# Reordering the router and mixing work between groups, with one division moved to ScalarE

## The chip, the cores and the metric

One NeuronCore of a Trainium2 chip runs the whole kernel. The metric is device time in microseconds (us) for one launch, as the median of three runs. The views of the profile come from one profiled execution, with a time and a span of its own.

## The reference, cut to what matters

```python
def cond(u, log_dt, C, log_A_real, A_imag, D, length):     # u: (128, 64, 1024)
    K = 2.0 * einsum('hn,hnl->hl', Ct, exp(P)).real         # one causal filter of 1024 taps per channel
    y = irfft(rfft(u, 2L) * rfft(K, 2L))[..., :L]           # causal convolution, channel by channel
    y = y + u * D[:, None]
    return y * (arange(L)[None, :] < length[:, None])       # mask by the length of each batch row

def ffn(hidden):                                            # tokens of width 1024
    logits = flat @ router_weight.T + router_bias           # 64 experts
    scores = softmax(logits)
    topk_w, topk_idx = top_k(scores, 8)                     # kept scores, not normalised again
    w_dense = scatter(topk_w, topk_idx)
    return flat * topk_w.sum(-1) + w_dense @ expert_bias

out = x + ffn(cond(x, ...))                                 # x: batch 128, channels 64, length 1024
```

A token of the second part is one batch row of one channel, 1024 samples wide, so there are 128 x 64 tokens.

## The kernel before, in words

The 64 channels are worked in 32 groups of two. For a group `g`, TensorE convolves both channels with Toeplitz tiles of the filters (tiles `toe`, `toe_f`, `toe_g`, read back from a DRAM scratch array `filters`), each product in three terms of a high part and a low part (`u_hi`, `u_lo`). VectorE masks the sums from PSUM into `zs`. TensorE then forms the router logits of the group, the logits are turned so that tokens lie on partitions, VectorE finds the eight largest, ScalarE takes exponentials, VectorE keeps the eight and divides by the sum, TensorE turns the weights back, and they are split into a high and a low half. Two products use them: the sum of the weights for each token (`weight_sums`) and the mix of the expert biases (`bias`). VectorE multiplies `zs` by the one (`scale`) and adds the other (`mix`), GpSimd adds `x` (`residual`), and SyncE stores the group.

The groups overlap. While group `g` is convolved, the router work is that of `g-1`, and the mixing is that of `g-2`. Each engine has a function `group(g, it, k)` which is its order for one group, written out by hand. `run` writes groups 0 to 3 and the last ones out, and loops over turns of four groups between them; `k` is the place in the turn. Once in a turn the tables for the next eight filters are made: `phases` (GpSimd) and two steps of `reduce_phases` (VectorE) at `k` = 0, three steps more at `k` = 1, `tables` (ScalarE) and `make_tables` (VectorE) at `k` = 2. All waits are on semaphores, and each engine works strictly in its order.

Names that the prediction uses, with their lines: on TensorE `logits` (L1109), `tokens` (the turning of the logits, L1118), `weights` (the turning of the weights, L1128), `weight_sums` (L1139), `bias` (L1152, L1154), `middle`, `odds` and `evens` (the three parts of the second channel's convolution, L1075), `filters_of` (L1029) and `convolve` (L1064). On VectorE `add_logits` (L806), `top` (L814 to L819), `weigh` (L825 to L833), `low_weights` (L840), `scale` (L847), `mix` (L856), `split` (L770), `split_pairs` (L777), `masked` (L798), `masked_odds` (L783), `masked_evens` (L789), `split_filter` (L764) and `reduce_phases` (L607 to L611). On ScalarE the exponentials (L536), `copy_middle` (L468), `split_pairs` (L462), `round_filter` (L490) and the copy of the weights (L520). On GpSimd `phases` (L351 to L359), `residual` (L367) and `add_pairs` (L375).

SyncE issues all DMAs. For each group it writes the filters of group `g+1` after `split_filter`, loads `toe`, `toe_f` and `toe_g` once that write is finished, stores group `g-3` (L313), loads `xs` (L316), and then `us` for a later group. There are four buffers `zs`, so `masked(g, ..., 0, 0)` waits until the store of group `g-4` has landed (L796).

Of the kernel before, what the change touches and what calls it, by code (L numbers as in the profile page):

```python
# [33 lines left out]
P = 128  # L34
# [31 lines left out]
def build(nc, x, x_rev, lens, modes, d_skip, router, router_bias, expert_bias, steps, offsets, l_index,  # L66
          identity, out):
    ctx = ExitStack()
    with ctx:
# [261 lines left out]
        def _(pool):  # L331
# [87 lines left out]
            def group(g, it, k):  # L419
                if k == 0 and there(g + UNROLL):  # L420
                    phases(it + 1)
                if there(g - 2):
                    residual(g - 2, it, k - 2, 0)
                if paired(g + 1):
                    add_pairs(g + 1, it + (k + 1) // UNROLL, (k + 1) % UNROLL)
                if there(g - 2):
                    residual(g - 2, it, k - 2, 1)
# [20 lines left out]
        def _(act):  # L448
# [21 lines left out]

            def sines(nb, c0=0, c1=HB, done=tab_dve, made=tab_act):

                act.wait_ge(done, STEPS * nb + 5)
                nc.scalar.activation(sn[:, c0:c1, :], ph[:, c0:c1, :], ACT.Sin, scale=TWO_PI).then_inc(made, 1)
# [39 lines left out]
            def group(g, it, k):  # L514
                if there(g - 2):

                    act.wait_ge(weight_mm, g - 1)
                    if not (isinstance(g, int) and g == 2):
                        act.wait_ge(bias_mm, 2 * (g - 2))
                    nc.scalar.activation(weight_t[:, :], weight_p, ACT.Copy).then_inc(weight_hi_ready, 1)  # L520
# [7 lines left out]
                if paired(g):  # L528
                    copy_middle(g)
                if k == 2 and there(g + UNROLL - k):  # L530
                    tables(it + 1)
                if there(g - 1):

                    act.wait_ge(max_step, 3 * g)
                    for j in range(2):
                        ins = nc.scalar.activation(escore[:, j, :], token[:, j, :], ACT.Exp,  # L536
                                                   bias=neg_max[:, j:j + 1], accum_out=esum[:, j:j + 1])
                    ins.then_inc(exp_done, 1)
                if paired(g + 1):
                    split_pairs(g + 1)  # L540
                if there(g + 2):
                    round_filter(g + 2)

# [32 lines left out]
        def _(dve):  # L576
# [246 lines left out]
            def weigh(g):  # L823
                dve.wait_ge(exp_done, g + 1)
                nc.vector.reciprocal(rsum[:, :], esum[:, :]).then_inc(kept_step, 1)  # L825

                dve.wait_ge(drop_done, g + 1)
                nc.vector.scalar_tensor_tensor(kept[:, :, :], dropped[:, :, :], LOWEST, escore[:, :, :],
                                               ALU.is_equal, ALU.mult).then_inc(kept_step, 1)
                dve.wait_ge(kept_step, 2 * g + 2)  # L830
                if not (isinstance(g, int) and g == 0):
                    dve.wait_ge(weight_mm, g)
                nc.vector.tensor_tensor(weight2[:, :, :, :], kept[:, :, :].unsqueeze(2).broadcast_to([P, 2, 2, E]),  # L833
                                        rsum[:, :].unsqueeze(2).unsqueeze(3).broadcast_to([P, 2, 2, E]), ALU.mult)\
                  .then_inc(weights_ready, 1)
# [42 lines left out]
            def last_weigh(j):  # L878

                dve.wait_ge(exp_done, G + j)  # L880
# [51 lines left out]
            def group(g, it, k):  # L932
                tables_next = there(g + UNROLL - k)
                if there(g - 2):
                    low_weights(g - 2)
# [7 lines left out]
                if isinstance(g, int) and g == 0:  # L943
                    dve.wait_ge(expert_hi_ready, 1)
                    nc.vector.tensor_tensor(ebt_lo[:, :], ebt[:, :], ebt_hi[:, :].bitcast(F32), ALU.subtract)\
                      .then_inc(expert_lo_ready, 1)
                if there(g - 2):
                    scale(g - 2, k - 2, 0)
                    mix(g - 2, k - 2, 0)
                    scale(g - 2, k - 2, 1)  # L950
# [3 lines left out]
                if there(g - 1):  # L954
                    add_logits(g - 1)
                    top(g - 1)
                if there(g - 2):
                    mix(g - 2, k - 2, 1)
                if there(g - 1):
                    weigh(g - 1)  # L960
# [8 lines left out]
                if tables_next and k == 1:  # L969
                    reduce_phases(it + 1, 0, HB, *steady, steps=(2, 3, 4))  # L970
# [8 lines left out]
            low_weights(G - 3)  # L979
# [34 lines left out]
        def _(pe):  # L1014
# [153 lines left out]
            def group(g, it, k):  # L1168
# [5 lines left out]
                if there(g - 2):  # L1174
                    weight_sums(g - 2)
                    bias(g - 2, 0)
                if paired(g):
                    middle(g, it, k)
                convolve(g, it, k, 0, 1)
                if there(g - 1):  # L1180
                    tokens(g - 1)
# [6 lines left out]
                if there(g + 2):  # L1188
                    filters_of(g + 2, it, k + 2)
                if paired(g):  # L1190
# [3 lines left out]
                if there(g - 1):  # L1194
                    weights(g - 1)
# [139 lines left out]
```

## Time and profile before

| | before |
|---|---|
| median of three runs | 666.83 us (666.25 to 668.11) |
| profiled execution, its time | 666.35 us |
| profiled execution, its span | 664.5 us |
| TensorE busy | 588.4 us, 89% of the span |
| VectorE busy | 546.5 us, 82% |
| GpSimd busy | 258.5 us, 39% |
| ScalarE busy | 186.9 us, 28% |
| bytes moved by DMA | 186.15 MB |

In the rows PE is TensorE, DVE VectorE, ACT ScalarE, POOL GpSimd and SPq the queue of SyncE. The span is what the profiler saw between the first and the last instruction; 1.85 us of the execution's time lie outside it. Busy time of TensorE is that of matmuls whose ends are modelled, so it can hold some waiting of its own.

### The profile page before, as it was taken

Reading aid. Unit: us, or ns where it says so; the run is one execution under the profiler, and the core shown is the slowest. Engines: PE = TensorE matmul, PEld = TensorE weight load, DVE = VectorE, ACT = ScalarE, POOL = GpSimd, SP = SyncE. Lnnn points to the kernel's source line nnn. Section 1 sums busy time; section 2 is a strip of 40 time slices with the busy share of each in tenths; the row PEclk is TensorE's granted clock in tenths of the full one; section 3 lists DMA queues with packets and bytes.
Section 4 is the critical chain, followed back from the end, with each engine's and each line's share of the span. In section 5 each row is a group of like instructions: output and inputs, shape, how many; then the busy total and the mean of one; then the engine's idle time right before and its main releaser. Section 6 shows DMA issues by size and latency. Waiting matters only on the chain.

```text
span 664.5 us, 11006 instructions
## 1 busy us (share of the span) xinstructions
PE 588.4 (89%) x3675; PEld 496.6 (75%) x3675; DVE 546.5 (82%) x971; ACT 186.9 (28%) x364; POOL 258.5 (39%) x148
## 2 busy tenths in 40 slices
PE   0689989989999899998999899998999989999996
PEld 0577778767887677787777778777788867888884
DVE  7795888987788897887898887889778889887775
ACT  4123322224122332214222232222521243222110
POOL 2260238223472317432373332831356322233224
PEclk9898999989999899998999999998999989999998
DMA  5468768879787779877788977887988778898853
GB/s 203 125 234 293 260 227 289 324 292 344 274 288 279 286 287 339 314 289 270 258 320 301 342 286 251 292 296 294 328 305 297 278 263 305 311 341 285 313 194 129
DMA packets 69513, 186.15 MB, mean 280 GB/s; under 512 B 8692, under 2 KB 40436, under 8 KB 57332
## 3 DMA queue, kind: packets, MB, share of 16 engines
q1 hardware_dynamic: 69492, 185.89, 77.7%
q8 instruction: 11, 0.18, 0.1%
q14 instruction: 10, 0.08, 0.0%
HBM read 151.14 MB, written 34.73 MB: 280 GB/s over the span
## 4 chain that ended last, share of the span: by engine, by line
PE 45%; DVE 27%; issue 13%; DMA 7%; ACT 3%; POOL 1%; SPq 1%; DVEq 1%; ACTq 0%
PE y L1064 20%; PE bank_t L1109 9%; PE y L1075 8%; DMA out_dram<-zs 5%; DVE weight L833 5%; PE bias_p L1152 2%; DVE zs L856 2%; PE bias_p L1154 2%; DVE dropped L819 2%; DVE zs L783 2%; DVE token L806 2%; DVE zs L798 2%; PE bank_s L1139 1%; DVE zs L789 1%; DVE top L814 1%
## 5 line engine op out<-in xcount | busy, mean ns | idle before, releaser
L367 POOL TENSOR_TENSOR zs<-zs,xs 128x1024 f32<-128x1024 f32 x62 | 149.1, 2405 | 365.7 <-DVE zs L856 355.3
L1064 PE MATMUL y<-u_hi,toe 128*128 128x512 f32 (+3 forms) x768 | 209.8, 348 | 3.4 <-DMA toe<-filters 2.1
L1064 PEld LDWEIGHTS y<-u_hi,toe 128*128 128x128 f32 x768 | 135.7, 190 | 16.9 <-DMA toe<-filters 3.3
L1064 PE MATMUL y<-u_lo,toe 128*128 128x512 f32 (+3 forms) x384 | 132.9, 355 | 0.0
L1075 PE MATMUL y<-u_hi,toe_g 128*128 128x512 f32 x480 | 119.2, 321 | 0.0
L798 DVE TENSOR_TENSOR zs<-y,mask 128x512 f32<-128x512 f32 x68 | 46.8, 690 | 67.5 <-PE y L1064 66.1
L1075 PEld LDWEIGHTS y<-u_hi,toe_g 128*128 128x128 f32 x480 | 85.6, 188 | 7.7
L1109 PE MATMUL bank_t<-zs,rwt 128*64 128x256 f32 x496 | 68.5, 423 | 19.4 <-DVE weight_t L840 17.2
L1064 PEld LDWEIGHTS y<-u_lo,toe 128*128 128x128 f32 x384 | 72.8, 190 | 8.0
L770 DVE TENSOR_TENSOR u_lo<-us,u_hi 128x2048 fp32r<-128x2048 f32 x32 | 78.6, 2457 | 0.0
L1075 PE MATMUL y<-u_lo,toe_g 128*128 128x512 f32 x240 | 77.4, 322 | 0.0
L856 DVE TENSOR_TENSOR zs<-zs,bias_p 128x1024 f32<-128x1024 f32 x62 | 75.4, 1215 | 1.2
L847 DVE TENSOR_TENSOR zs<-zs,bank_s 128x1024 f32<-128x1024 f32 x62 | 75.1, 1211 | 0.6 <-PE bank_s L1139 0.5
L833 DVE TENSOR_TENSOR weight<-kept,rsum 128x256 f32<-128x256 f32 x31 | 73.1, 2357 | 1.1
L1109 PEld LDWEIGHTS bank_t<-zs,rwt 128*64 128x64 f32 x496 | 38.9, 147 | 44.3 <-DVE zs L789 22.4
L1152 PE MATMUL bias_p<-weight_t,ebt_hi 128*128 128x256 f32 x248 | 65.4, 296 | 0.1
L536 ACT ACTIVATE escore<-token,neg_max 128x64 f32<-128x64 f32 x62 | 21.1, 341 | 153.9 <-DVE neg_max L816 153.9
L1154 PE MATMUL bias_p<-weight_t,ebt_lo 128*128 128x256 f32 x248 | 62.0, 283 | 0.0
L454 ACT ACTIVATE u_hi<-us 128x2048 fp32r<-128x2048 f32 x32 | 60.9, 1904 | 0.0
L1075 PE MATMUL y<-s_hi,toe_f 128*128 128x512 f32 (+1 forms) x240 | 58.4, 316 | 0.0
L1152 PEld LDWEIGHTS bias_p<-weight_t,ebt_hi 128*128 128x128 f32 x248 | 48.6, 196 | 0.9 <-DVE zs L856 0.4
L1154 PEld LDWEIGHTS bias_p<-weight_t,ebt_lo 128*128 128x128 f32 x248 | 48.2, 194 | 0.0
(154 smaller groups left out, 774.0 us busy)
## 6 DMA issues: line engine op xcount, KB each, us to landing
us<-in_x_rev SPq DMA_DIRECT2D x32, 1024.0 KB, 12.4
toe_g<-filters SPq DMA_DIRECT2D x32, 1024.0 KB, 8.9
xs<-in_x SPq DMA_DIRECT2D x32, 1024.0 KB, 12.9
toe<-filters SPq DMA_DIRECT2D x31, 1024.0 KB, 5.4
out_dram<-zs SPq DMA_DIRECT2D x31, 1024.0 KB, 10.8
toe_f<-filters SPq DMA_DIRECT2D x60, 256.0 KB, 6.5
filters<-k_parts SPq DMA_DIRECT2D x32, 34.0 KB
out_dram<-zs SPq DMA_DIRECT2D x2, 512.0 KB, 2.9
```

The costliest lines, as they stand in the source:

```text
L367: nc.gpsimd.tensor_tensor(zs[k % 4][:, cs, :, :], zs[k % 4][:, cs, :, :], xs[k % 2][:, cs, :, :], ALU.add).then_inc(final, 1)
L454: nc.scalar.activation(u_hi[k % 2][:, :, :, :], us[k % 2][:, :, :, :], ACT.Copy)\
L770: nc.vector.tensor_tensor(u_lo[k % 2][:, :, :, :], us[k % 2][:, :, :, :], u_hi[k % 2][:, :, :, :].bitcast(F32), ALU.subtract)\
L798: nc.vector.tensor_tensor(zs[k][:, cs, j, :], y[j][:, cs, :], mask[:, cs, :], ALU.mult)\
L833: nc.vector.tensor_tensor(weight2[:, :, :, :], kept[:, :, :].unsqueeze(2).broadcast_to([P, 2, 2, E]), rsum[:, :].unsqueeze(2).unsqueeze(3) ...
L847: nc.vector.tensor_tensor(zv, zv, wsum_p.unsqueeze(1).broadcast_to([P, HALF, 2 * B]), ALU.mult)\
L856: nc.vector.tensor_tensor(zv, zv, bias_p[:, :, :, :].rearrange("p t q n -> p q t n"), ALU.add)\
L1064: ins = nc.tensor.matmul(y[j][:, lo:hi, :], tiles[k % 2][:, part, d * P:(d + 1) * P], u[:, lo - d:hi - d, j, :], start=(n == 0), stop=(n = ...
L1075: ins = nc.tensor.matmul(into[:, d:HALF, :], tile(part, d), moving[:, 0:HALF - d, :], start=first and n == 0, stop=n == len(work) - 1, ski ...
L1109: ins = nc.tensor.matmul(logit_p[odd * E:(odd + 1) * E, :], rwt[:, 2 * q + odd, :], zs[k % 4][:, 2 * q + odd, :, :], start=(q == 0), stop= ...
L1152: nc.tensor.matmul(bias_p[:, odd, q, :], ebt_hi[:, cols], weight_t[:, :], start=True, stop=False)
L1154: ins = nc.tensor.matmul(bias_p[:, odd, q, :], ebt_lo[:, cols], weight_t[:, :], start=False, stop=True)
```

## The change: what it does

On TensorE, `tokens(g-1)` moves ahead of `middle`, and `weights(g-1)` ahead of `evens`. On VectorE, `add_logits` and `top` of `g-1` move ahead of the first `scale` of `g-2`, `weigh` ahead of the first `mix`; the last part of `weigh`, the product of the kept scores with the reciprocal of their sum (L833), is taken out and done by ScalarE as two activations (`scale_weights`). `low_weights(g-1)` now stands in group `g`, ahead of `masked_evens(g)`, where `low_weights(g-2)` stood at the start of the group. The three table steps of `k` = 1 on VectorE (`reduce_phases` steps 2 to 4) move from the end of that group to a place ahead of `add_logits`, and `tables` moves on ScalarE from `k` = 2 to `k` = 1. GpSimd gets two waits: `phases` waits for `split(g+1)`, and at `k` = 2 the first `residual` waits for `make_tables`.

```diff
 # GpSimd, group
                 if k == 0 and there(g + UNROLL):
+                    pool.wait_ge(u_lo_ready, g + 2)
                     phases(it + 1)
+                if k == 2 and there(g + UNROLL - k):
+                    pool.wait_ge(tab_dve, STEPS * it + 2 * STEPS)
                 if there(g - 2):
                     residual(g - 2, it, k - 2, 0)
...
 # ScalarE
+            def scale_weights(g):
+                act.wait_ge(kept_step, 2 * g + 2)
+                if not (isinstance(g, int) and g == 0):
+                    act.wait_ge(weight_mm, g)
+                for j in range(2):
+                    ins = nc.scalar.activation(weight2[:, j, :, :], kept[:, j, :].unsqueeze(1).broadcast_to([P, 2, E]),
+                                               ACT.Copy, scale=rsum[:, j:j + 1])
+                ins.then_inc(weights_ready, 1)
...
 # VectorE, weigh
+                if not (isinstance(g, int) and g == 0):
+                    dve.wait_ge(weights_ready, g)
                 dve.wait_ge(exp_done, g + 1)
                 nc.vector.reciprocal(rsum[:, :], esum[:, :]).then_inc(kept_step, 1)
...
-                dve.wait_ge(kept_step, 2 * g + 2)
-                if not (isinstance(g, int) and g == 0):
-                    dve.wait_ge(weight_mm, g)
-                nc.vector.tensor_tensor(weight2[:, :, :, :], kept[:, :, :].unsqueeze(2).broadcast_to([P, 2, 2, E]),
-                                        rsum[:, :].unsqueeze(2).unsqueeze(3).broadcast_to([P, 2, 2, E]), ALU.mult)\
-                  .then_inc(weights_ready, 1)
...
 # TensorE, group
+                if there(g - 1):
+                    tokens(g - 1)
                 if paired(g):
                     middle(g, it, k)
                 convolve(g, it, k, 0, 1)
-                if there(g - 1):
-                    tokens(g - 1)
...
+                if there(g - 1):
+                    weights(g - 1)
                 if paired(g):
                     evens(g, k)
                 else:
                     convolve(g, it, k, 1, 1)
-                if there(g - 1):
-                    weights(g - 1)
```

The next rows are the order of instructions of one group on ScalarE, in the groups written out behind the loop, in the kernel before. `u_hi` is the high half of the input, `y` the copy of the middle product, `s_hi` the high half of the pairs, `k_parts` that of the filters.

```order
L520 ACTIVATE weight_t<-bank_t 128x256
L454 ACTIVATE u_hi<-us 128x2048
L526 ACTIVATE logit_t<-bank_t,rbias 128x256
L468 ACTIVATE y<-y 128x512
L536 ACTIVATE escore,esum<-token,neg_max 128x64 x2
L462 ACTIVATE s_hi<-pairs 128x512
L490 ACTIVATE k_parts<-bank_s 34x2x64
```

The same place on ScalarE in the changed kernel (its line numbers are its own).

```order
L459 ACTIVATE u_hi<-us 128x2048
L535 ACTIVATE logit_t<-bank_t,rbias 128x256
L541 ACTIVATE escore,esum<-token,neg_max 128x64 x2
L473 ACTIVATE y<-y 128x512
L482 ACTIVATE weight<-kept,rsum 128x128 x2
L467 ACTIVATE s_hi<-pairs 128x512
L505 ACTIVATE k_parts<-bank_s 34x2x64
L559 ACTIVATE weight_t<-bank_t 128x256
```

The exponentials moved ahead of the copy of `y`, the division came in behind it, and the copy of the weights went from the start of the next group to the end of this one, behind `s_hi`, which waits for GpSimd's `add_pairs`.

The next rows are VectorE's order in the kernel before, from `split` to the end of the same group.

```order
L770 TENSOR_TENSOR u_lo<-us,u_hi 128x2048
L847 TENSOR_TENSOR zs<-zs,bank_s 128x1024
L856 TENSOR_TENSOR zs<-zs,bias_p 128x1024
L847 TENSOR_TENSOR zs<-zs,bank_s 128x1024
L798 TENSOR_TENSOR zs<-y,mask 128x4x128
L806 TENSOR_REDUCE token<-bank_t 128x128
L814 MAX top<-token 128x8 x2
L816 TENSOR_SCALAR neg_max<-top 128x2
L819 MATCH_REPLACE dropped<-top,token 128x64 x2
L856 TENSOR_TENSOR zs<-zs,bias_p 128x1024
L825 RECIPROCAL rsum<-esum 128x2
L828 SCALAR_TENSOR_TENSOR kept<-dropped,escore 128x128
```

The same stretch of VectorE in the changed kernel, from behind `split`.

```order
L823 TENSOR_REDUCE token<-bank_t 128x128
L831 MAX top<-token 128x8 x2
L833 TENSOR_SCALAR neg_max<-top 128x2
L836 MATCH_REPLACE dropped<-top,token 128x64 x2
L861 TENSOR_TENSOR zs<-zs,bank_s 128x1024
L845 RECIPROCAL rsum<-esum 128x2
L848 SCALAR_TENSOR_TENSOR kept<-dropped,escore 128x128
L870 TENSOR_TENSOR zs<-zs,bias_p 128x1024
L861 TENSOR_TENSOR zs<-zs,bank_s 128x1024
L815 TENSOR_TENSOR zs<-y,mask 128x4x128
L870 TENSOR_TENSOR zs<-zs,bias_p 128x1024
L800 TENSOR_TENSOR zs<-y,mask 128x4x128
```

The tokens, the eight largest and the kept scores now stand ahead of all mixing but one `scale`, and the product `weight<-kept,rsum` (L833 before) is gone from this engine.

## Rows read from the trace of the kernel before

**Rows 1.** Waits of TensorE: who waited for whom, us in total, times, longest.

```profile
PE bank_t L1128 <- DVE weight L833: 26.7, 29, 2.5
...
PE bank_t L1109 <- DVE weight_t L840: 17.2, 13, 1.8
```

**Rows 2.** Timeline of TensorE: start, length, line, operation, [idle before, releaser].

```profile
67.40 1.95 PE L1109 MATMUL bank_t<-zs,rwt 128*64 128x256 f32 x16 [1.05 <-DVE weight_t L840]
...
144.88 3.17 PE L1109 MATMUL bank_t<-zs,rwt 128*64 128x256 f32 x16 [1.81 <-DVE weight_t L840]
...
320.18 0.44 PE L1128 MATMUL bank_t<-ident,weight 128*128 128x128 f32 x2 [1.49 <-DVE weight L833]
...
322.50 1.95 PE L1109 MATMUL bank_t<-zs,rwt 128*64 128x256 f32 x16
...
325.55 0.39 PE L1075 MATMUL y<-s_hi,toe_f 128*128 128x512 f32 x1
...
335.20 0.41 PE L1029 MATMUL bank_s<-tab_v,tab_w 128*34 128x64 f32 x4
...
338.35 0.44 PE L1128 MATMUL bank_t<-ident,weight 128*128 128x128 f32 x2 [0.67 <-DVE weight L833]
...
537.15 2.91 PE L1109 MATMUL bank_t<-zs,rwt 128*64 128x256 f32 x16 [1.81 <-DVE weight_t L840]
...
612.24 1.95 PE L1109 MATMUL bank_t<-zs,rwt 128*64 128x256 f32 x16
```

**Rows 3.** Line L833: count, shortest, median and longest duration in ns.

```profile
L833 DVE TENSOR_TENSOR weight<-kept,rsum x31: 424/2495/2516, 62.7 to 638.2; 128x256 f32<-128x256 f32 x31
```

**Rows 4.** Timeline of VectorE, one instruction of line L833.

```profile
317.66 2.47 DVE L833 TENSOR_TENSOR weight<-kept,rsum 128x256 f32<-128x256 f32 x1
```

**Rows 5.** Timeline of GpSimd.

```profile
317.44 2.40 POOL L367 TENSOR_TENSOR zs<-zs,xs 128x1024 f32<-128x1024 f32 x1 [5.66 <-DVE zs L856]
...
330.57 1.29 POOL L375 TENSOR_TENSOR pairs<-us 128x512 f32<-128x512 f32 x1
...
337.97 1.65 POOL L351 TENSOR_TENSOR ph<-turn_hi,st 128x768 f32<-128x768 f32 x1
...
343.24 3.30 POOL L359 TENSOR_TENSOR dec<-decay,st 128x640 f32<-128x640 f32 x1
```

**Rows 6.** Two stretches: length, busy time by engine, TensorE's clock, DMA share, GB/s.

```profile
297.60:320.20 22.60, 19.30 (x114) 16.10 (x114) 19.11 (x34) 8.75 (x14) 6.07 (x3) 0.92 0.83 312
...
591.90:610.00 18.10, 17.42 (x114) 14.86 (x114) 14.76 (x25) 4.69 (x10) 6.01 (x3) 1.00 0.86 312
```

**Rows 7.** Timeline of VectorE, from the turned logits to the next mix.

```profile
332.91 0.41 DVE L806 TENSOR_REDUCE token<-bank_t 128x128 f32<-128x256 f32 x1
...
334.29 1.21 DVE L856 TENSOR_TENSOR zs<-zs,bias_p 128x1024 f32<-128x1024 f32 x1
```

**Rows 8.** Groups of ScalarE by line: count, busy us, mean ns, idle before.

```profile
L536 ACT ACTIVATE escore<-token,neg_max 128x64 f32<-128x64 f32 x62 | 21.1, 341 | 153.9 <-DVE neg_max L816 153.9
L462 ACT ACTIVATE s_hi<-pairs 128x512 fp32r<-128x512 f32 x30 | 18.5, 615 | 10.4 <-POOL pairs L375 10.4
...
L520 ACT ACTIVATE weight_t<-bank_t 128x256 fp32r<-128x256 f32 x30 | 11.1, 370 | 5.2 <-PE bank_t L1128 4.5
```

**Rows 9.** Timeline of VectorE, the first step of `reduce_phases` in two turns.

```profile
45.16 1.60 DVE L607 TENSOR_SCALAR ph_int<-ph 128x768 f32<-128x768 f32 x1 [0.47 <-POOL ph L356]
...
279.02 0.54 DVE L607 TENSOR_SCALAR ph_int<-ph 128x768 f32<-128x768 f32 x1
```

**Rows 10.** Timeline of SyncE's queue: two filter writes and the store between them.

```profile
595.21 0.28 SPq L271 DMA_DIRECT2D filters<-k_parts  x1
...
600.27 0.62 SPq L313 DMA_DIRECT2D out_dram<-zs  x1
...
613.70 0.28 SPq L271 DMA_DIRECT2D filters<-k_parts  x1
```

**Rows 11.** Timeline of VectorE, the first `masked` behind that store.

```profile
612.79 0.69 DVE L798 TENSOR_TENSOR zs<-y,mask 128x512 f32<-128x512 f32 x1 [0.42 <-DMA out_dram<-zs]
```

More of the change, by code:

```diff
@@ L514, in group @@
             def group(g, it, k):
[L515 to L520, printed above, removed]
                 if there(g + 1):
@@ L527, in group @@
                       .then_inc(logit_t_ready, 1)
[L528 to L531, printed above, removed]
                 if there(g - 1):
@@ L538, in group @@
                     ins.then_inc(exp_done, 1)
+                if paired(g):
+                    copy_middle(g)
+                if there(g - 1):
+                    scale_weights(g - 1)
+                if k == 1 and there(g + UNROLL - k):
+                    tables(it + 1)
                 if paired(g + 1):
@@ L542, in group @@
                     round_filter(g + 2)
+                if there(g - 1) and there(g + 1):
+                    act.wait_ge(weight_mm, g)
+                    if not (isinstance(g, int) and g == 1):
+                        act.wait_ge(bias_mm, 2 * (g - 1))
+                    nc.scalar.activation(weight_t[:, :], weight_p, ACT.Copy).then_inc(weight_hi_ready, 1)
             run(act, group, G)
@@ L878, in last_weigh @@
             def last_weigh(j):
+                if j == 0:
+                    dve.wait_ge(weights_ready, G - 1)
                 dve.wait_ge(exp_done, G + j)
@@ L933, in group @@
                 tables_next = there(g + UNROLL - k)
-                if there(g - 2):
-                    low_weights(g - 2)
                 if paired(g):
@@ L946, in group @@
                       .then_inc(expert_lo_ready, 1)
+                if tables_next and k == 1:
+                    reduce_phases(it + 1, 0, HB, *steady, steps=(2, 3, 4))
+                if there(g - 1):
+                    add_logits(g - 1)
+                    top(g - 1)
                 if there(g - 2):
                     scale(g - 2, k - 2, 0)
+                if there(g - 1):
+                    weigh(g - 1)
+                if there(g - 2):
                     mix(g - 2, k - 2, 0)
@@ L953, in group @@
                 masked(g, it, k, 0, 1)
-                if there(g - 1):
-                    add_logits(g - 1)
-                    top(g - 1)
                 if there(g - 2):
                     mix(g - 2, k - 2, 1)
-                if there(g - 1):
-                    weigh(g - 1)
                 if paired(g):
@@ L968, in group @@
                     reduce_phases(it + 1, 0, HB, *steady, steps=(0, 1))
-                if tables_next and k == 1:
-                    reduce_phases(it + 1, 0, HB, *steady, steps=(2, 3, 4))
+                if there(g - 1):
+                    low_weights(g - 1)
                 if paired(g):
@@ L978, in _ @@
             last = (G - 1, G // UNROLL - 1, UNROLL - 1)
-            low_weights(G - 3)
             scale(G - 3, UNROLL - 3, 0)
@@ L1176, in group @@
                     bias(g - 2, 0)
+                if there(g - 1):
+                    tokens(g - 1)
                 if paired(g):
@@ L1179, in group @@
                 convolve(g, it, k, 0, 1)
-                if there(g - 1):
-                    tokens(g - 1)
                 if there(g - 2):
@@ L1189, in group @@
                     filters_of(g + 2, it, k + 2)
+                if there(g - 1):
+                    weights(g - 1)
                 if paired(g):
@@ L1193, in group @@
                     convolve(g, it, k, 1, 1)
-                if there(g - 1):
-                    weights(g - 1)
             run(pe, group, G - 1)
```

## The prediction

> **What bounds the kernel now.** I read first who waits for whom on TensorE, since it is the busiest engine. Two waits stand out [rows 1]: `weights` (L1128) waits for the product L833 on VectorE, 26.7 us in 29 groups, and `logits` (L1109) waits for `low_weights` (L840), 17.2 us in 13 groups. The reader is to see that both belong to one chain, the kept weights on their way through VectorE, and that they come at the end of a group, where TensorE has nothing else to do.
>
> Then the timeline, for the price of a group without them [rows 2]. From the end of the wait at 320.18 to the next `logits` at 322.50 are 2.32 us with no stop; from there to `weights` at 338.35 are 15.85 us, of which 0.67 are the wait. So a group costs 2.32 + 15.85 - 0.67 = 17.50 us of TensorE. From `logits` at 144.88 to 537.15 there are 20 groups, five turns: 392.27 us, 78.45 a turn, 19.61 a group. A turn of four clean groups would be 70.0. The 8.45 us between are those waits, and a price behind them: in the `k` = 2 group the granted clock is 0.92 of the 2.4 GHz level over the stretch, in a later group 1.00, and for 114 matmuls in each TensorE is busy 19.30 us against 17.42 [rows 6]. That slow stretch begins behind the longest stops (1.49 to 1.81 us in rows 2).
>
> Why is VectorE late? L833 has 256 elements a partition and takes 2.50 us in the median, but 0.42 at its shortest [rows 3]. One of them starts at 317.66 and ends at 320.13; GpSimd's `residual`, which the `mix` just ahead of it released, runs from 317.44 to 319.84 [rows 4, 5]. Both operands of L833 lie in SBUF, as both of `residual`'s do. So it stands still for some 2.05 us until GpSimd's instruction ends, and `weights` waits behind it.
>
> **The parts, with u as us behind the start of `logits`.** Rows 2 give `middle` at u = 3.05 (325.55), `filters_of` at 12.70 (335.20), and the next `logits` at 17.50 in a clean group.
>
> *Tokens and weights earlier.* `tokens` moves to u = 3.05. From `add_logits` to the instruction behind `top` are 1.38 us (332.91 to 334.29) [rows 7], so from 3.3 to 4.7; the exponentials, two of 0.34 [rows 8], run beside `scale`, which I take as long as `mix`, 1.21 [rows 7]. The kept scores are then there at about u = 6.4, ScalarE's two activations, as long as two exponentials, at 7.1. `weights` now needs them at 13.1, so 6 us are in hand; even three table steps ahead of `add_logits` at `k` = 1, each at the 1.60 of the longest in rows 9, are covered. L833's 2.50 us leave VectorE, and both waits of rows 1 go. If that cover were gone, `weights` would wait as before, in the middle of the group. The division adds 0.7 us to ScalarE, busy 28%, ahead of its wait for `add_pairs`: it costs nothing.
>
> *Low weights earlier, and the new wait.* `low_weights(g-1)` now stands ahead of `masked_evens(g)`, for which the next `logits` waits. It needs ScalarE's copy, which is queued behind `split_pairs` and so behind GpSimd's `add_pairs`. Between the end of `add_pairs` and the end of `masked_evens` lie `split_pairs` 0.62, a filter copy like an exponential 0.34, the copy 0.37 [rows 8], `low_weights` like `add_logits` 0.41 [rows 7] and a mask of 0.69 [rows 11]: 2.4 us. So `add_pairs` is harmless up to u = 15.1; behind that each us costs TensorE one. In a plain group `mix` ends at about 7.7, `residual` takes 2.40, `add_pairs` 1.29 [rows 5]: 11.4. At `k` = 2 `residual` now waits for `make_tables` too, six steps, which at the 0.54 of a table step [rows 9] are 3.2 us: 14.6. At `k` = 0 `phases` takes up to 8.6 us (337.97 to 346.54) [rows 5], from the end of `split`, which stands ahead of `add_logits` and so ends by 3.3: 11.9, then 3.7 more, 15.6. One group of four may lose 0.5.
>
> *Table steps against GpSimd.* At `k` = 0 the steps 0 and 1 on VectorE now meet the second `residual`, which before was over. Such a step took 0.54 us alone and 1.60 in the first turn [rows 9]. They start at about 13.5, behind the mask of 0.69 that follows `odds` at 12.70. Two at 1.60 end at 16.7, `low_weights` and `masked_evens` (1.1) at 17.8: 0.3 us of stop. Waiting out a whole `residual` (2.05 as in L833) and then another as well ends at 20.9: 3.4 us. I take 1.0, nearer to the rows on this instruction; the lateness of `add_pairs` is in the same wait and not counted again. The Trainium skill says (SBUF — State Buffer, Who interferes with whom) that of two such instructions the second to start stands still for all of the first. By that rule the dear end holds. L833 in rows 4 agrees with it.
>
> *Transfers.* The stores and loads go round once a group: filter write, tile loads, store, then `masked` waits for a store, then the next write. Where TensorE's groups came every 18.1 us, the DMA engines were 0.86 busy [rows 6], and there was once a stop: write at 595.21, store issued at 600.27, `masked` at 612.79 after 0.42 us of waiting for a store, next write at 613.70 [rows 10, 11]. That round took 18.49 us, more than the clean 17.50. It was one stop in the last three such groups, so part of it is jitter. A turn is bounded by 71.0 (TensorE, with the 1.0 above) and 4 x 18.49 = 74.0 (every round like that one). I take 72.0, nearer to the lower end, since a turn of rounds at 18.1, 72.4, hardly stopped.
>
> *Sum.* From 67.40 to 612.24 are 28 groups, 544.84 us [rows 2]. Five turns fall from 392.27 to 360.0. The first four groups, 77.48 (67.40 to 144.88), become 72.0, and the last four, 75.09 (537.15 to 612.24), where no tables are made, 71.0. Together 503.0, 41.8 less. I count nothing for the start and the tail (a wait of 1.05 goes at 67.40, the division's way through ScalarE is a little longer at the end; 1.5 either way). The profiled execution of 666.35 (span 664.5) becomes 624.5; the median shown is 0.5 above it, so 625.
>
> **The rivals.**
>
> *Clean.* Neither the collision nor the transfers bind: seven turns of 70.0 are 490, 54.8 less, 612. For it: GpSimd is idle for most of the time, and the loads have several us in hand. Against it: the round of 18.49.
>
> *Transfers bind.* Each round takes 18.49: 7 x 74.0 = 518, 26.8 less, 640. The stop that shows it is `masked` waiting for `out_dram`, and TensorE's `weight_sums` waiting for `split_filter` behind it. For it: the 0.86 and the one stop. Against it: that stop was 0.42.
>
> *Collisions at the dear end.* By the mechanism of L833, a turn is 70 + 3.4 + 1.0 for six turns, and 71 for the last: 517, 27.4 less, 639. The page on SBUF named above is this rule.
>
> *The change does not do what it says.* The 2.05 us of standing pass to the next VectorE instruction with two SBUF operands, `s_lo` or `u_lo`, ahead of `logits`. At 1.5 a group of 28, the gain is all but gone: 41.8 - 42 = 0, 666; half of that, 645. Against it: the second `mix` runs beside `odds` and should end near u = 12.1, the second `residual` 2.40 later at 14.5, and `s_lo` comes behind `masked_evens`, near 16.
>
> *Slower.* `add_pairs` late in every group, as set out above: from u = 15.1 each us costs one, and from 16.6 in all 28 groups (28 x 1.5 = 42) the gain is eaten; at 17.2 the time is 683. My plain group has it at 11.4, so it needs 5 us that no row shows.
>
> **How the numbers follow.** Forecast (617 to 633) 0.47; clean (609 to 617) 0.2; transfers 0.14; dear collisions 0.09; the change not doing what it says 0.06, half of it below 666 by enough; slower 0.04. The range from 610 to 641 leaves out the last two and the edges of the others. A measurement of this kernel tells 0.3% (2 us) from no change. Faster 0.94, same 0.02, slower 0.04.
>
> **What would show it.** L1128 should have no wait for VectorE, L1109 none for `low_weights`, and no line like L833 should be in VectorE's list. A turn between `logits` starts should be near 72, and the granted clock 1.00 in all four groups. The wait left should be `logits` behind `masked_evens` in the `k` = 1 group, with a table step of 1.6 us or more before it. Waits of `masked` for `out_dram` over 20 us in all would make the transfers the bound; waits of ScalarE for `add_pairs` in each group would make the prediction wrong.

## The result and the profile after

The changed kernel takes 633.11 us in the median of 4 runs (631.38 to 635.42), against 666.54 of the kernel before in the same session: the ratio is 0.9504, with a 95% interval from 0.946 to 0.9548. The sign and most of the size came as forecast; the time is 8 us above the 625. The profiled execution took 635.42 us (span 633.2).

Four waits of the changed kernel, from the list over all engines (engine, line, whom it waited for; us in total, times, longest):

```profile
ACT s_hi L467 <- POOL pairs L375: 133.3, 29, 11.1
...
DVE zs L815 <- DMA out_dram<-zs: 44.4, 23, 3.3
DVE weight_t L854 <- ACT weight_t L559: 27.7, 23, 2.4
...
PEld bank_s L1155 <- DVE k_parts L781: 22.8, 19, 1.9
```

And the longest waits of TensorE alone behind the start, same columns, to be held against [rows 1]:

```profile
PE bank_s L1155 <- DVE k_parts L781: 14.4, 15, 1.4
PE bank_t L1125 <- DVE zs L806: 6.2, 6, 1.1
```

Both waits of [rows 1] are gone: `weights` (now L1144) waits for nobody on VectorE, and `logits` (now L1125) no longer waits for `low_weights`. In their place stand two that were small before: VectorE's first `masked` (L815) waits 44.4 us in all for a store to land, and behind it TensorE's `weight_sums` (L1155) waits for `split_filter` (L781). In the kernel before, these two waits were:

```profile
PEld bank_s L1139 <- DVE k_parts L764: 3.1, 8, 0.4
...
DVE zs L798 <- DMA out_dram<-zs: 0.4, 1, 0.4
```

`logits` waits for `masked_evens` (L806) 6.2 us in 6 times, once in each `k` = 0 group. VectorE's 27.7 us for ScalarE's copy (L559) stand ahead of `masked_evens` too, but none of them falls in these six groups. ScalarE's own wait for `add_pairs`, ahead of that copy, is 133.3 us in 29 times, against 10.4 us in [rows 8].

The page of the profile names the chain that ended last, by engine, first before and then after:

```profile
PE 45%; DVE 27%; issue 13%; DMA 7%; ACT 3%; POOL 1%; SPq 1%; DVEq 1%; ACTq 0%
```

```profile
DMA 48%; PE 26%; DVE 11%; issue 7%; SPq 7%; POOL 1%; ACT 0%; DVEq 0%
```

Nearly half of that chain is now a transfer that somebody waits for. The timeline of TensorE gives the price; these are the first groups of two turns of four:

```profile
283.50 1.73 PE L1125 MATMUL bank_t<-zs,rwt 128*64 128x256 f32 x14
...
358.09 1.95 PE L1125 MATMUL bank_t<-zs,rwt 128*64 128x256 f32 x16
```

That turn took 74.59 us. The seven turns from 67.44 to 580.97 took 70.15, 72.51, 73.40, 74.59, 74.79, 74.71 and 73.38, 513.53 in all, where the forecast had 503.0 (72.0 for the first, 5 x 72.0, and 71.0 for the last). So the first turn was faster than forecast, and the later ones were slower. That loads in hand at the start were used up would fit, but is argued, not shown.

The same turn in the columns of [rows 6] (length, busy time of PE, PEld, DVE, ACT and POOL, clock, DMA share, GB/s):

```profile
283.50:358.09 74.59, 69.90 (x453) 59.41 (x452) 59.06 (x103) 25.63 (x53) 30.00 (x16) 1.00 0.84 307
```

The granted clock is 1.00 (the 2.4 GHz level), where a `k` = 2 group had 0.92 in [rows 6]. TensorE is busy 69.90 of 74.59 us, and the DMA engines are not full either: 0.84. Where the rest of their time went is seen in one round of SyncE's queue (start, length of the issue, line, transfer):

```profile
374.54 0.33 SPq L306 DMA_DIRECT2D us<-in_x_rev  x1
379.50 0.29 SPq L271 DMA_DIRECT2D filters<-k_parts  x1
383.57 0.38 SPq L279 DMA_DIRECT2D toe<-filters  x1
384.16 0.94 SPq L284 DMA_DIRECT2D toe_f<-filters  x2
385.35 0.38 SPq L288 DMA_DIRECT2D toe_g<-filters  x1
385.90 0.38 SPq L313 DMA_DIRECT2D out_dram<-zs  x1
```

and in the DMA share (the number before the last) of four stretches of it:

```profile
379.50:381.50 2.00, 2.00 (x15) 1.87 (x16) 2.00 (x2) 0.00 (x0) 0.00 (x0) 1.00 1.01 406
...
382.60:384.00 1.40, 1.40 (x8) 1.19 (x8) 1.40 (x5) 1.20 (x5) 0.00 (x0) 1.00 0.11 34
384.00:386.00 2.00, 2.00 (x11) 1.69 (x11) 2.00 (x5) 0.70 (x2) 0.51 (x1) 1.00 0.65 166
386.00:398.00 12.00, 10.78 (x77) 9.00 (x75) 5.95 (x11) 3.57 (x5) 5.52 (x3) 1.00 0.98 360
```

The engines are full while `us` comes in, then all but idle at 0.11 until the tile loads, which waited for the filter write, have begun, and then at 0.98 for the rest of the round. The gap is 0.89 x 1.4 + 0.35 x 2.0 = 1.95 us in this round. The turn from 283.50 has a gap at each of its four filter writes:

```profile
288.50:292.00 3.50, 3.50 (x21) 3.10 (x20) 3.36 (x13) 1.69 (x7) 0.00 (x0) 1.00 0.25 92
307.00:311.00 4.00, 4.00 (x23) 3.47 (x22) 3.96 (x12) 1.95 (x7) 0.50 (x1) 1.00 0.38 105
325.00:329.50 4.50, 4.50 (x25) 3.92 (x25) 4.36 (x12) 1.25 (x5) 4.11 (x3) 1.00 0.32 106
344.50:348.00 3.50, 3.50 (x20) 3.06 (x19) 3.29 (x12) 0.34 (x2) 0.00 (x0) 1.00 0.31 104
```

Together they are 0.75 x 3.5 + 0.62 x 4.0 + 0.68 x 4.5 + 0.69 x 3.5 = 10.6 us, 2.4 to 3.1 a round. The engines were idle for 0.16 x 74.59 = 11.9 us of the turn, so nearly all of their idle time lies in these gaps. Their busy time, 62.7 us, and the gaps make 73.3 of the 74.59 us.

### The profile page after: what moved, and what is told of

It is laid out like the page before. It is cut to its first block, busy times and chain, and to the rows that moved or that the text cites. A ratio compares the mean times of both kernels' runs of the same rounds, so it can differ in the third digit from the quotient of the medians.

```text
span 633.2 us, 11099 instructions
## 1 busy us (share of the span) xinstructions
PE 574.0 (91%) x3675; PEld 487.0 (77%) x3675; DVE 487.8 (77%) x940; ACT 208.4 (33%) x426; POOL 239.3 (38%) x148
## 4 chain that ended last, share of the span: by engine, by line
DMA 48%; PE 26%; DVE 11%; issue 7%; SPq 7%; POOL 1%; ACT 0%; DVEq 0%
DMA out_dram<-zs 35%; DMA filters<-k_parts 12%; PE y L1080 10%; PE y L1091 7%; SPq L284 3%; PE bank_t L1125 3%; DVE ph_int L624 2%; PE bias_p L1168 2%; SPq L279 1%; SPq L288 1%; PE bias_p L1170 1%; DVE zs L815 1%; DVE k_parts L781 1%; DVE u_lo L787 1%; DMA toe<-filters 1%
## 5 line engine op out<-in xcount | busy, mean ns | idle before, releaser
L815 DVE TENSOR_TENSOR zs<-y,mask 128x512 f32<-128x512 f32 x68 | 46.6, 687 | 61.5 <-DMA out_dram<-zs 44.4
L1080 PEld LDWEIGHTS y<-u_lo,toe 128*128 128x128 f32 x384 | 72.7, 189 | 7.7
L787 DVE TENSOR_TENSOR u_lo<-us,u_hi 128x2048 fp32r<-128x2048 f32 x32 | 73.4, 2294 | 0.0
L1125 PE MATMUL bank_t<-zs,rwt 128*64 128x256 f32 x496 | 62.0, 393 | 9.2 <-DVE zs L806 6.2
L1168 PE MATMUL bias_p<-weight_t,ebt_hi 128*128 128x256 f32 x248 | 62.5, 286 | 2.7 <-DVE zs L870 2.7
L467 ACT ACTIVATE s_hi<-pairs 128x512 fp32r<-128x512 f32 x30 | 19.0, 632 | 133.3 <-POOL pairs L375 133.3
L1091 PE MATMUL y<-s_hi,toe_f 128*128 128x512 f32 (+1 forms) x240 | 60.9, 326 | 0.0
L1125 PEld LDWEIGHTS bank_t<-zs,rwt 128*64 128x64 f32 x496 | 33.6, 139 | 35.0 <-DVE zs L806 10.6
L1168 PEld LDWEIGHTS bias_p<-weight_t,ebt_hi 128*128 128x128 f32 x248 | 46.7, 188 | 8.8 <-DVE zs L870 7.7
L1091 PEld LDWEIGHTS y<-u_lo,toe_g 128*128 128x128 f32 x240 | 45.2, 189 | 2.6
```

The lines of the kernel that those rows point to most:

```text
L787: nc.vector.tensor_tensor(u_lo[k % 2][:, :, :, :], us[k % 2][:, :, :, :], u_hi[k % 2][:, :, :, :].bitcast(F32), ALU.subtract)\
L815: nc.vector.tensor_tensor(zs[k][:, cs, j, :], y[j][:, cs, :], mask[:, cs, :], ALU.mult)\
L1080: ins = nc.tensor.matmul(y[j][:, lo:hi, :], tiles[k % 2][:, part, d * P:(d + 1) * P], u[:, lo - d:hi - d, j, :], start=(n == 0), stop=(n = ...
L1091: ins = nc.tensor.matmul(into[:, d:HALF, :], tile(part, d), moving[:, 0:HALF - d, :], start=first and n == 0, stop=n == len(work) - 1, ski ...
L1125: ins = nc.tensor.matmul(logit_p[odd * E:(odd + 1) * E, :], rwt[:, 2 * q + odd, :], zs[k % 4][:, 2 * q + odd, :, :], start=(q == 0), stop= ...
L1168: nc.tensor.matmul(bias_p[:, odd, q, :], ebt_hi[:, cols], weight_t[:, :], start=True, stop=False)
```

## The experiments

Three theories were held against each other.

- **A, the ring over the store.** `masked` waits for the store of four groups back; `split_filter` is right behind it on VectorE; then the filter write, its end, the tile loads, and behind them the next store. A round of that ring is longer than 17.28 us of TensorE.
- **B, one stream with a gap.** All transfers go through the same DMA engines one after the other; the bytes of a group and the gap at the filter write together are longer than 17.28 us. The wait of `masked` is only where this shows.
- **C, collisions** of GpSimd and VectorE set the turn, and the waits for DMA fill slack.

**The store ahead of the filter write and the loads.**

```diff
+ (store of g - 3, with its wait for final)
  if there(g + 1):
      write_filter(g + 1)
      load_tiles(g + 1, k + 1)
- (store of g - 3, with its wait for final)
```

> The changed kernel, with SyncE's store of the mixed tiles of group g-3 issued ahead of the filter write and the four tile loads of group g+1, instead of behind them. Theory A (the ring over the store: masked waits for the store of four groups back, which stands behind the loads, which stand behind the filter write): the 4.4 us a turn of four groups that is over four times 17.28 us goes away in all but the k = 0 groups, 609 to 614 us, and VectorE's waits for the store fall from 44.4 us to under 5. Theory B (the filter write's round trip and the bytes of a round fill the queue, whatever the order in it): the idle stretch of the queue between write and toe loads stays, the wait passes from masked to the toe tiles or to the split of the filter, 624 to 633 us. Theory C (the collisions of GpSimd and VectorE set the turn, and the waits for DMA only fill slack): 630 to 634 us.

Measured: 648.62 us, ratio 0.9723 (0.9706 to 0.974), 15 us worse than the changed kernel. No theory had that. Its waits for DMA, in order of size (from the whole list):

```profile
PE y L1080 <- DMA toe<-filters: 27.3, 18, 2.5
PEld y L1080 <- DMA toe<-filters: 9.9, 6, 2.1
```

`masked` no longer waits for a store, as A had it, but TensorE waits for `toe` instead. SyncE's queue shows why:

```profile
290.26 0.29 SPq L271 DMA_DIRECT2D filters<-k_parts  x1
300.66 0.41 SPq L279 DMA_DIRECT2D toe<-filters  x1
```

From the write to the loads that wait for it are 10.40 us. The engines were at 1.02 from 290.2 to 299.0, then at 0.27 for 1.6 us and at 0.01 for 1.4 us. So the write of 34 KB landed only when the store and `us` ahead of it had been worked off, and the gap came behind that. B's "whatever the order" fell with this run, since the order decides what the write stands behind.

**Half of the store's bytes.** Only the first half of each group's columns is stored in the loop; half of the output of those groups is left out.

```diff
- sp.dma_start(out[g - 3], zs[(k - 3) % 4][:, :, :, :]...)
+ sp.dma_start(out[g - 3]...[:, 0:HALF, :], zs[(k - 3) % 4][:, 0:HALF, :, :]...)
```

> The changed kernel, which stores only the first half of the columns of each of the groups that the loop stores (half of their output is left out); the order of all transfers is unchanged. Theory A: the store lands some 1.8 to 2 us sooner in each round, more than the mean 1.9 us that masked waits, 612 to 618 us. Theory B: a round of the queue is shorter by half a store, so also 612 to 620 us; A and B part on the first run, not here. Theory C: 630 to 634 us, since the transfers were not what set the turn.

Measured: 613.22 us, ratio 0.9209 (0.9185 to 0.9234). C is out: 20 us came off by bytes alone, with all of VectorE's and GpSimd's work unchanged.

**No collision.** GpSimd's second `residual` of the `k` = 0 group waits for the two table steps.

```diff
+ if k == 0 and there(g + UNROLL):
+     pool.wait_ge(tab_dve, STEPS * it + STEPS + 2)
  if there(g - 2):
      residual(g - 2, it, k - 2, 1)
```

> The changed kernel, in which GpSimd's second residual of the k = 0 group waits until VectorE has finished the two table steps, so that they no longer run side by side. Theory A and B: the k = 0 group gets shorter, but the ring over the transfers keeps the turn, 629 to 634 us. Theory C: the 1 to 1.2 us that the two table steps and their followers are stretched by comes off each of seven turns, 623 to 627 us.

Measured: 639.71 us, ratio 0.9585 (0.9567 to 0.9603), slower than the changed kernel, which no theory had. The later `residual` makes the store later, and VectorE's wait for stores grew to 56.0 us in 27 times from 44.4; that the one causes the other is argued, not shown.

**The filter write from ScalarE's queue.**

```diff
  (SyncE)    - write_filter(g + 1)
  (ScalarE)  + if there(g + 1):
             +     write_filter(g + 1)      # between logit_t and the exponentials
```

> The changed kernel, with the filter write of group g+1 issued from ScalarE, on a queue of its own, so that it does not stand behind the loads of us and xs in SyncE's queue; the toe loads still wait for it. Theory A and B: the time from the issue of the write to that of the toe loads falls from 3.9 to 4.2 us to about 2.3 us, as in the kernel before, and the queue's idle stretch goes; the turn falls by up to four times 1.1 us, 609 to 620 us. Theory C: 630 to 634 us.

Measured: 639.49 us, ratio 0.9602 (0.9582 to 0.9623). A and B both missed. ScalarE's queue and SyncE's, in the round with the longest way of the write:

```profile
307.93 0.25 ACTq L463 DMA_DIRECT2D filters<-k_parts  x1
```

```profile
312.45 0.38 SPq L279 DMA_DIRECT2D toe<-filters  x1
```

and the DMA share around it:

```profile
307.90:310.90 3.00, 3.00 (x22) 2.87 (x23) 2.86 (x6) 0.00 (x0) 0.00 (x0) 1.00 0.89 355
310.90:312.70 1.80, 1.80 (x11) 1.53 (x10) 1.80 (x9) 1.25 (x5) 0.00 (x0) 1.00 0.15 47
```

On a queue of its own the write still takes 4.52 us in this round until the loads behind it are issued, and 3.98 us in the median of the writes between 125 and 560 us, as in the changed kernel (3.98). The gap at 0.15 is still there once the loads ahead have drained. So it is not SyncE's queue that the write waits in. The Trainium skill says (DMA: Bandwidth & Descriptors, Issuing engines are not separate DMA queues) that transfers begun by ScalarE and by SyncE run on the same DMA engines, and (same page, Queues, rings and completion order) that a transfer's semaphore increment on a DMA engine lands only after that engine's earlier writes, across its queues. The trace agrees with both: 3.98 us, not the 2.3 that I expected. Why the kernel became 6 us slower is left open; `k_parts` ended at 307.75 and the write went out 0.18 later.

**The split of the filter ahead of `masked`**, which is to open the ring of A without a byte less.

```diff
+ if there(g + 1) and not (g == 0):
+     split_filter(g + 1)
  masked(g, it, k, 0, 0)
  if there(g + 1):
-     split_filter(g + 1)
      split(g + 1, k + 1)
```

> The changed kernel, with VectorE's split of the next group's filter (0.27 us) moved one place forward, ahead of the first masked product that waits for the store; nothing else is changed, no byte less is moved. Theory A, made sharper after the first four runs (a ring: store lands, masked, split_filter right behind it, filter write, its round trip of 4.2 us, tile loads, and the store behind them, 10.8 us until it lands; 1.1 + 4.2 + 2.4 + 10.8 = 18.5 us a group against 17.28 us of TensorE): the write no longer waits for the store, the ring is open, VectorE's waits for the store fall from 44.4 us to under 15, 612 to 620 us. Theory B (the bytes of a group and the fixed gap at the filter write fill the queue, in whatever order): the same gap and the same bytes, 629 to 634 us. Theory C (collisions on GpSimd and VectorE): 630 to 634 us.

Measured: 630.40 us, ratio 0.9471 (0.9447 to 0.9495); its interval overlaps that of the changed kernel. A, as it was set out, falls. SyncE's queue in a `k` = 0 group:

```profile
318.10 0.29 SPq L271 DMA_DIRECT2D filters<-k_parts  x1
326.41 0.38 SPq L279 DMA_DIRECT2D toe<-filters  x1
```

and the DMA share:

```profile
318.10:324.90 6.80, 6.80 (x48) 5.43 (x47) 3.53 (x5) 0.73 (x2) 0.47 (x1) 1.00 1.00 417
324.90:326.60 1.70, 1.70 (x9) 1.43 (x8) 1.67 (x7) 0.64 (x4) 1.70 (x2) 1.00 0.25 88
326.60:328.00 1.40, 1.40 (x11) 1.25 (x10) 1.40 (x3) 0.61 (x3) 1.40 (x2) 1.00 0.40 102
```

The write goes out earlier, 8.31 us ahead of the loads (4.4 to 9.5 between 125 and 560 us), and here it is no sooner home: the loads start 8.1 us behind `logits`, as in the same group of the changed kernel (8.0). The engines are at 1.00 for 6.80 us, and then comes the same gap, 0.75 x 1.7 + 0.60 x 1.4 = 2.1 us. What changed is where the time is lost: in the turn from 283.77 us three groups took 17.26 us and the `k` = 0 group 21.19, and five of the seven turns stayed at 73.0 to 74.8. VectorE's wait for the store did not fall either (50.3 us in 21 times), so the run takes the write out from behind that wait and doesn't remove the wait.

**The store in the gap**: behind the filter write, ahead of the wait for its end.

```diff
  if there(g + 1):
      write_filter(g + 1)
+ (store of g - 3, with its wait for final)
+ if there(g + 1):
      load_tiles(g + 1, k + 1)
- (store of g - 3, with its wait for final)
```

> The changed kernel, with the store of group g-3 issued right behind the filter write and ahead of the wait for its end, so that it fills the gap in which the queue stands idle; the write itself is not behind it, as it was in the kernel with the early store. Theory A (ring): the store lands 2.4 us and the toe loads' share of the 10.8 us sooner, so masked waits no more, but the toe loads stand behind 1 MB of store (about 2.5 us), 612 to 630 us. Theory B (the queue is full): the gap of about 1.5 us a group is filled, up to 1.4 us a group gained in 28 groups, 612 to 622 us. Theory C: 630 to 634 us.

Measured: 613.23 us, ratio 0.921 (0.919 to 0.923), with all bytes moved and nothing left out: the fastest version that does all of the work, 20 us under the changed kernel by moving one transfer. It is within A's span and B's, so it doesn't part them; the run before it had spoken against A. SyncE's queue:

```profile
311.68 0.29 SPq L271 DMA_DIRECT2D filters<-k_parts  x1
312.26 2.85 SPq L312 DMA_DIRECT2D out_dram<-zs  x1
319.22 0.41 SPq L279 DMA_DIRECT2D toe<-filters  x1
```

the DMA share from the store to the first bytes of the tiles:

```profile
314.00:317.50 3.50, 3.50 (x20) 3.11 (x19) 3.31 (x11) 1.25 (x5) 3.50 (x3) 1.00 1.03 431
317.50:319.40 1.90, 1.90 (x11) 1.69 (x10) 1.90 (x2) 0.55 (x2) 1.90 (x2) 1.00 0.82 337
319.40:320.40 1.00, 1.00 (x9) 0.92 (x8) 1.00 (x2) 0.15 (x1) 0.91 (x2) 1.00 0.16 57
```

The loads wait longer for the write, 7.54 us, and it does no harm, since the store moves meanwhile: what is left of the gap is 0.18 x 1.9 + 0.84 x 1.0 = 1.2 us. The chain that ended last, from the page, and a turn of TensorE:

```profile
PE 74%; DMA 12%; DVE 9%; issue 2%; POOL 1%; ACT 0%; DVEq 0%; SPq 0%
```

```profile
275.99 1.95 PE L1126 MATMUL bank_t<-zs,rwt 128*64 128x256 f32 x16
...
346.12 1.95 PE L1126 MATMUL bank_t<-zs,rwt 128*64 128x256 f32 x16
```

The same turn in the columns of [rows 6]:

```profile
275.99:346.12 70.13, 69.31 (x453) 59.51 (x452) 58.59 (x103) 25.84 (x53) 30.01 (x16) 1.00 0.90 327
```

TensorE bounds the kernel again for most of the time. The turn is 70.13, and the first four turns are alike within 0.01 us. The DMA engines are idle for 0.10 x 70.13 = 7.0 us of it, 4.9 less than in the changed kernel's turn of 74.59, and the turn is 4.46 shorter. The last two turns took 71.52 and 72.68, with TensorE waiting for `toe` (7.5 us in 8 times in the whole run), so the transfers are not far behind.

**Each half of the change alone.** First the division alone (the product on ScalarE, the order of before), then the order alone (the product on VectorE, the new order):

```diff
  (on the kernel before)
- nc.vector.tensor_tensor(weight2..., kept..., rsum..., ALU.mult)
+ scale_weights(g - 1)                 # ScalarE, behind the exponentials
```

```diff
  (on the changed kernel)
- scale_weights(g - 1)
+ nc.vector.tensor_tensor(weight2..., kept..., rsum..., ALU.mult)   # in weigh
```

> The kernel before, with one part of the change alone: the kept scores times the reciprocal are made on ScalarE right behind the exponentials; the order of the work on VectorE and TensorE stays that of before. If the product that GpSimd's residual stretched on VectorE was all that the turn of 78.45 us lost (the chain of the L833 wait in the rows of before), most of the gain comes with it, 636 to 645 us; if the place of the weights' transposes and of the shared sum in TensorE's order is what counts, 655 to 667 us.

> The changed kernel with the product of kept scores and reciprocal back on VectorE, behind the kept scores, and all of the new order kept. If the new order is what brings the gain, since the product no longer stands beside the residual on GpSimd and its end is not waited for, 631 to 637 us; if the division on ScalarE is needed, 645 us or more.

Measured: 632.12 us (ratio 0.9502, 0.9481 to 0.9522) and 631.52 us (0.949, 0.9469 to 0.9511). The first is below both of its ranges, the second within the first of its own. Neither can be told from the whole change, 0.9504. That may mean that each half does all of the work, or that all three stand on one floor, a time that the transfers set whatever the engines do. The next runs put the store in the gap in each, by the same edit.

> The kernel before, with the store of group g-3 issued behind the filter write and ahead of the wait for it, and nothing else: the place in SyncE's queue that took 20 us off the changed kernel. By theory B (one stream of transfers with a gap, a floor of about 630 us) the kernel before, whose groups take 19.6 us by its chain of VectorE and GpSimd, is not bound by it: 660 to 668 us. A rival: the gap costs the kernel before as well, 645 to 655 us.

> The division alone (order as before), with the store in the gap, so that the floor of the transfers no longer hides what it is worth. If the division alone takes the whole chain of before away, 611 to 616 us, level with the whole change with the store in the gap (613.2 us); if the order is needed for a part of it, 618 to 630 us: with this order the transposes of the weights still wait for ScalarE's product.

> The order alone (product on VectorE), with the store in the gap. If the order alone takes the whole chain away, 611 to 616 us; if the product on VectorE is still paid for, 617 to 630 us.

| | order of transfers as it was | store in the gap |
|---|---|---|
| kernel before | 665.5 to 666.9 (medians of the sessions) | 665.50, ratio 1.0005 (0.9993 to 1.0017) |
| division alone | 632.12 | 625.37, ratio 0.9411 (0.9386 to 0.9436) |
| order alone | 631.52 | 623.88, ratio 0.9374 (0.9349 to 0.94) |
| whole change | 633.11 | 613.23, ratio 0.921 (0.919 to 0.923) |

The transfers had hidden what the halves are worth. In the kernel before, the gap costs nothing; that its groups of 19.6 us leave room for it is B's reading, and its forecast held. Filling the gap takes 7 to 8 us off either half and 20 off the whole change. With it filled, each half takes 40 to 42 us off the kernel before and both together 52. The turns say the same: 72.7 us in the division alone, 72.0 in the order alone, 70.14 in both. In the division alone `logits` still waits for `low_weights` (TensorE, same columns as above):

```profile
PE bank_t L1119 <- DVE weight_t L848: 12.8, 11, 1.8
```

In the order alone the product is still on VectorE (with the store in the gap; columns as in [rows 3]):

```profile
L849 DVE TENSOR_TENSOR weight<-kept,rsum x31: 424/425/1366, 58.3 to 594.3; 128x256 f32<-128x256 f32 x31
```

It takes 425 ns in the median, against 2495 in [rows 3]: away from `residual`, the product no longer stands still. The six that took 1.36 to 1.37 us are those of the `k` = 0 groups with tables. Each started 0.22 or 0.23 us after the start of the last instruction of `phases` on GpSimd (1.31 us) and ended just behind it; the other 25 ran beside no GpSimd instruction and took 0.42 to 0.43.

**The store in the gap and no collision.** The two edits above together.

> The whole change with the store in the gap, and GpSimd's second residual of the k = 0 group held back until VectorE has done its two table steps. If the collision, freed from the transfers, costs the forecast 1.0 us a turn, 605 to 609 us; if the wait only puts the residual later, or the collision costs nothing on TensorE, 612 to 620 us.

Measured: 622.36 us, ratio 0.9329 (0.9295 to 0.9364), above both ranges and 9 us above the same kernel with the collision; the runs go from 616.33 to 625.83, and the trace is of the slowest of them. Its first two turns took 69.59 and 69.60 us against 70.14 with the collision, so the collision is worth 0.54 us a turn where nothing else binds (two turns of one execution). The later turns took 72.8 to 73.9, with TensorE waiting for tiles:

```profile
PE y L1083 <- DMA toe<-filters: 18.1, 18, 2.0
```

against 7.5 us in 8 times with the collision left in. That the held-back `residual` lets SyncE's store, and the loads behind it, start later would fit, but no run shows it, and the cause stays open.

## Why the prediction was right, and where it was off

**The chain through VectorE** was the bound, as read from [rows 1 to 4], and it goes: both waits are gone and the clock is 1.00 over the turn shown. What the prediction did not see is that either half breaks the chain almost alone. The new order parts the product from `residual`, the division takes the product off VectorE, and each is worth 40 to 42 us where transfers don't hide it.

**The copy behind `add_pairs`** is harmless, as forecast, though the sign named for it came: ScalarE waits for `add_pairs` in nearly every group, 133.3 us in 29 times. The sign was ill chosen: ScalarE is there early, and its waiting is slack. With the store in the gap, `add_pairs` ends 13.2, 13.6, 14.4 and 11.2 us behind `logits` at `k` = 0 to 3, under the bound of 15.1 (the forecast had 15.6 at `k` = 0, 14.6 at `k` = 2 and 11.4 in a plain group), and no wait of `logits` comes behind it. In the changed kernel it ends as late as 16.2, in `k` = 2 groups stretched to over 18 us, and no such wait comes there either.

**The clean group** was put at 17.50 us and a clean turn at 70.0. The cleanest groups take 17.26, and the turn with the store in the gap takes 70.14, which is the clean turn with the collision in it. The forecast for that was 71.0.

**The collision** is there, where it was put. VectorE's first table step of a `k` = 0 group and GpSimd's second `residual`, each in its engine's timeline:

```profile
410.17 2.65 DVE L624 TENSOR_SCALAR ph_int<-ph 128x768 f32<-128x768 f32 x1
```

```profile
409.98 2.42 POOL L367 TENSOR_TENSOR zs<-zs,xs 128x1024 f32<-128x1024 f32 x1
```

The step ends at 412.82, just behind the `residual` at 412.40, so it stood for the whole of it; the second step took 0.96. The Trainium skill's rule (SBUF — State Buffer, Who interferes with whom), by which the second to start stands still, holds for this pair. The wait of `logits` behind `masked_evens`, the one that was named, is 6.2 us in 6 times, 1.1 at the longest; without the collision a turn is 0.54 us shorter. So the price is half to all of the 1.0 taken, and far from the 3.4 of the dear end. Only one of the two steps stood still. The 3.4 isn't what its terms add up to, either: two steps of 0.54, each behind 2.05 of standing, and the 1.1 behind them end at 13.5 + 5.18 + 1.1 = 19.8, a stop of 2.3.

**The transfers are the step that failed.** The prediction bounded a turn by 71.0 and 74.0 and took 72.0, "nearer to the lower end, since a turn of rounds at 18.1, 72.4, hardly stopped". Measured were 73.4 in the mean of seven turns and 74.6 to 74.8 in three in the steady part, above the upper bound. Of the 10.5 us that the seven turns exceed their forecast, 10.0 lie in the five that were put at 72.0 each (370.00 against 360.0; the first was 1.85 under, the last 2.38 over). The sign set for it, over 20 us of waiting of `masked` for `out_dram`, came with 44.4, and the wait of `weight_sums` for `split_filter` behind it with 14.4: the rival *Transfers bind* is what happened. That the time still came near the forecast is in part luck: the first turn was below its 72.0, and the lower bound of 71.0 was about 1 us too high, since the cleanest group takes 17.26 us and not 17.50. The 640 of *Transfers bind* is 7 us above the median: 4.5 of them since it took 74.0 for all seven turns (518) and the first took 70.15, and 2.3 since the profiled execution, 635.42, is itself that much above the median.

The mechanism behind that term was half right. The round does go through write, loads, store and `masked`, but a ring of waits alone doesn't set it: with the write taken out from behind `masked` the time stayed. Half of the store's bytes gave 20 us, which both theories had, and so did the store in the gap. What fits these three is one stream of transfers that is full except for a gap in each round, 2.4 to 3.1 us in the turn shown, between the end of the loads ahead of the filter write and the first bytes of the tiles that wait for it: its sum comes to 73.3 of 74.59 us. B's ranges missed the other three runs, all on the slow side (648.6, 639.7 and 639.5 us), so the stream is the best account here and not a whole one. The 0.42 us of [rows 11] were read as the size of the stop. They came after only three groups at 18.1 us; the changed kernel's first turn, too, was near the price of TensorE alone (70.15), and the fourth to the sixth took 74.6 to 74.8.

*Clean* (612) was not the case, but 613.2 is what the kernel gives once the gap is filled. *The change does not do what it says* and *Slower* show no sign in the waits of TensorE; of *Slower* only the harmless wait of ScalarE was seen.

## What to carry to other kernels

Before a faster chain of engines is priced, add up one round of the transfers with its gaps. In this kernel the DMA engines run dry behind a small write that loads wait for, and issuing the write earlier (630.4 us) or from another queue (639.5) gained little or nothing against 633.1. Try to give them a transfer that nobody waits for soon, behind the write and ahead of the wait (613.2 here); ahead of the write it made things worse (648.6). And when each half of a change measures the same as the whole, look for something that hides the difference, such as a floor of the transfers; take it away, and measure the halves again.

## What was not expected of the hardware

The time from a filter write of 34 KB to the issue of the loads that wait for it changed with what was in flight on the DMA engines, and not with the queue. In the median of the writes between 125 and 560 us it was 2.28 us in the kernel before, 3.98 in the changed kernel, 3.98 from ScalarE's queue, 6.5 when the write is issued earlier, and 9.6 behind a store and a load of 1 MB each. And SyncE's issue of the store, 0.37 us behind the loads, took up to 4.4 us with the store behind `us` and the write, 2.6 in the median. The place in the queue alone doesn't do it, since the kernel before with the store in the same place issued it in 0.36 us; no run here shows what does.
